# Quarter normalisation and three-product fp32r experts in a six-layer decoder kernel

**Profiler page.** The page is one execution under the profiler, slowest core; times in us unless marked ns, Lnnn a source line. Parts: engine busy times, 40 slices in busy tenths (PEclk is TensorE's granted clock), DMA queues, the critical chain, the costliest instruction groups (busy, mean ns, idle before and its releaser), DMA issues. The chain is left out here.

```text
span 1762.6 us, 21228 instructions
## 1 busy us (share of the span) xinstructions
PE 1455.1 (83%) x6565; PEld 872.9 (50%) x6565; DVE 911.2 (52%) x1756; ACT 543.7 (31%) x1011; POOL 679.5 (39%) x961
## 2 busy tenths in 40 slices
PE   7999999999999788999699886668589973199950
PEld 4565556555555674454466532224345433077740
DVE  4665566556655457554440379982665533011125
ACT  3444544454444323334322230004314331022100
POOL 3777777877788414000200114552400002500024
PEclk9999999999999889999799888779899995599985
DMA  3331222122213318420000000000433102333323
GB/s 88 80 88 40 54 53 50 42 49 54 53 38 87 106 50 139 96 38 2 1 0 0 1 1 0 1 0 1 112 46 48 20 1 72 122 104 124 98 63 110
DMA packets 73605, 93.82 MB, mean 53 GB/s; under 512 B 15025, under 2 KB 50882, under 8 KB 73154
## 3 DMA queue, kind: packets, MB, share of 16 engines
q1 hardware_dynamic: 70034, 84.30, 19.5%
q0 software_dynamic: 3072, 8.39, 1.5%
q10 hardware_dynamic: 432, 0.26, 0.0%
HBM read 46.00 MB, written 16.91 MB: 36 GB/s over the span
## 5 line engine op out<-in xcount | busy, mean ns | idle before, releaser
L710 ACT ACTIVATE x_tok<-mla_banks 128x512 f32<-128x512 f32 (+3 forms) x384 | 168.7, 489 | 296.7 <-PE mla_banks L603 287.3
L485 POOL TENSOR_TENSOR mla_sums_by_key<-mla_sums_by_key,x_tok 128x512 f32<-128x512 f32 (+3 forms) x256 | 225.4, 902 | 25.3 <-POOL x_tok L462 11.8
L619 PE MATMUL mla_banks<-x_tok,mla_v_tok 128*64 128x512 f32 (+3 forms) x768 | 145.7, 500 | 22.8 <-POOL x_tok L462 22.4
L783 DVE TENSOR_REDUCE mla_part_max<-mla_banks 128x1 f32<-128x512 f32 (+3 forms) x256 | 132.6, 579 | 59.8 <-PE mla_banks L545 33.9
L602 PE MATMUL mla_banks<-mla_q_split,mla_k_high 128*128 128x512 f32 (+3 forms) x384 | 147.6, 392 | 0.5 <-DMA mla_q_and_shift<-mla_shift_rows 0.2
L1298 ACT ACTIVATE x_scratch<-x_banks 128x512 f32<-128x512 f32 x160 | 90.7, 599 | 136.2 <-PE x_banks L1224 102.2
L603 PE MATMUL mla_banks<-mla_q_and_shift,mla_k_low_and_one 128*128 128x512 f32 (+3 forms) x384 | 130.4, 348 | 0.0
L1359 DVE TENSOR_REDUCE x_neg_max<-x_banks 128x2 f32<-128x308 f32 x256 | 105.9, 471 | 36.7 <-PE x_banks L1191 36.6
L1693 PE MATMUL gla_acc<-gla_q_state,gla_collect 128*128 128x512 f32 x128 | 84.9, 798 | 47.2 <-POOL gla_q_state L1769 47.0
L1769 POOL TENSOR_TENSOR gla_q_state<-gla_state,gla_q_chan 128x1024 f32<-128x1024 f32 x32 | 77.1, 2410 | 112.3 <-DVE gla_state L1890 112.3
L1148 POOL TENSOR_TENSOR x_tok<-x_tok,x_bias_out 128x1024 f32<-128x1024 f32 x8 | 19.0, 2375 | 258.9 <-PE x_banks L1232 258.9
(11 more groups left out here) (264 smaller groups left out, 2991.9 us busy)
## 6 DMA issues: line engine op xcount, KB each, us to landing
mla_k_high<-mla_k_high SPq DMA_DIRECT2D x64, 128.0 KB, 2.3
mla_q_and_shift<-mla_q_split SPq DMA_DIRECT2D x64, 128.0 KB, 2.3
mla_inv_sum<-mla_inverse_sums SPq DMA_DIRECT2D x32, 256.0 KB, 3.9
x_q_stack<-x_chan_high SPq DMA_DIRECT2D x64, 128.0 KB
moe_w<-in_moe_w SPq DMA_DIRECT2D x16, 512.0 KB, 6.3
rows_by_expert<-zeros SPq DMA_DIRECT2D x10, 512.0 KB, 4.1
moe_x_expert<-rows_by_expert SPq DMA_DIRECT2D x8, 640.0 KB, 4.9
results_by_expert<-moe_y_expert SPq DMA_DIRECT2D x8, 640.0 KB, 4.2
```

Of the source, the lines that this page charges most:

```text
L485: nc.gpsimd.tensor_tensor(so_far, before, pT[:, slot + h, 0:n], ALU.add).then_inc(add_done, 1)
L619: done = nc.tensor.matmul(outp[HEAD[h], BANK - n:], v[:, half * SEQ_TILES + j, h, :], pT[:, slot + h, 0:n], start=(j == 0), stop=(j == QT ...
L710: nc.scalar.activation(pT[:, c % PR, 0:n], ring_t[:, c % TR, 0:n], ACT.Exp).then_inc(exp_done, 1)
L783: nc.vector.tensor_reduce(dst, side_bank(at)[:, 0:size], AX, ALU.max, negate=True).then_inc(n_free, 1)
```

**Old kernel.**

| what | us |
|---|---|
| median of 3 runs (1761.41 to 1766.51) | 1763.82 |
| profiled execution: own time / span in the trace | 1764.63 / 1762.6 |
| PE, DVE, ACT, POOL busy | 1455.1, 911.2, 543.7, 679.5 |
| experts, first transpose to last down tile added | 1535.8 to 1699.3 |
| Gelu of an up block, 384 / 256 columns (ACT) | 0.58 / 0.47 |
| rounding of 128x1024 to fp32r, latent attention (ACT) | 1.05 |
| subtraction of 128x1024, latent attention (DVE) | 1.22 |
| cross-attention 1: last statistics to last transposed copy | 1452.78 to 1464.91 |
| scaling of a tile / transposes of one normalisation | 0.41 / 6.2 |

**Task.**

```python
def _layernorm(x, axis=-1, eps=1e-05):
    m = jnp.mean(x, axis=axis, keepdims=True)
    v = jnp.var(x, axis=axis, keepdims=True)
    return (x - m) / jnp.sqrt(v + eps)
# x = _layernorm(x + layer(x)) after each of:
# latent attention, cross-attention 0, LoRA feed-forward,
# gated linear attention, cross-attention 1, mixture of experts
# the experts: E = 8, each token to its K = 2 best, capacity 640 rows, D = 256, F = 512
# y[e] = gelu(x_rows[e] @ w1[e] + b1[e]) @ w2[e] + b2[e]
```

**Patch.** Statistics, power and scaling now go by quarters of four tiles. After latent attention, the LoRA layer and gated linear attention they stay in the block of their own. Cross-attention takes them into its side work (with the transposes and a copy by VectorE), and the expert layer into its gather loop, with the final store. Each expert product becomes three fp32r products of rounded parts and remainders: ScalarE rounds weights, tokens and hidden values, VectorE subtracts to get the remainders. Transposes of the next expert's tokens stand between down tiles, and the loop over experts is written out. The diff is cut.

```diff
+QUARTERS = 4
+QUARTER = TILES // QUARTERS
+def quarter_statistics(core, dve, nth, g):
+    nc = core.nc
+    s_dve, var_ready = core.ln_sems[0], core.ln_sems[1]
+    mine = slice(g * QUARTER, (g + 1) * QUARTER)
+    for t in range(g * QUARTER, (g + 1) * QUARTER):
+        last = nc.vector.bn_aggr(core.mean_var[:, t, :], core.stats[:, t, :])
+    last.then_inc(s_dve, 1)
+    dve.wait_ge(s_dve, QUARTERS * nth + g + 1)
+    nc.vector.tensor_scalar(core.var_eps[:, mine], core.mean_var[:, mine, 1], EPS, None, ALU.add).then_inc(var_ready, 1)
+def quarter_power(core, pool, nth, g):
+    nc = core.nc
+    var_ready, rstd_ready = core.ln_sems[1], core.ln_sems[2]
+    mine = slice(g * QUARTER, (g + 1) * QUARTER)
+    pool.wait_ge(var_ready, QUARTERS * nth + g + 1)
+    nc.gpsimd.tensor_tensor(core.rstd[:, mine], core.var_eps[:, mine], core.minus_half[:, mine], ALU.pow).then_inc(rstd_ready, 1)
+def quarter_scaled(core, dve, nth, g):
+    nc = core.nc
+    rstd_ready, x_ready = core.ln_sems[2], core.ln_sems[3]
+    dve.wait_ge(rstd_ready, QUARTERS * nth + g + 1)
+    for t in range(g * QUARTER, (g + 1) * QUARTER):
+        nc.vector.tensor_scalar(core.x[:, t, :], core.x[:, t, :], core.mean_var[:, t, 0:1],
+                                core.rstd[:, t:t + 1], ALU.subtract, ALU.mult).then_inc(x_ready, 1)
...
-            step = Links(dve, s_dve, nth)
-            for t in range(TILES):
-                last = nc.vector.bn_aggr(core.mean_var[:, t, :], core.stats[:, t, :])
-            step.after(last)
-            nc.vector.tensor_scalar(core.var_eps[:, :], core.mean_var[:, :, 1], EPS, None, ALU.add).then_inc(var_ready, 1)
-            dve.wait_ge(rstd_ready, nth + 1)
-            for t in range(TILES):
-                nc.vector.tensor_scalar(core.x[:, t, :], core.x[:, t, :], core.mean_var[:, t, 0:1],
-                                        core.rstd[:, t:t + 1], ALU.subtract, ALU.mult).then_inc(x_ready, 1)
+            for g in range(QUARTERS):
+                quarter_statistics(core, dve, nth, g)
+            for g in range(QUARTERS):
+                quarter_scaled(core, dve, nth, g)
...
-        if g > 0 and s in (3, 6, 9, 12):
-            out.append(("y_chan", g - 1, (3, 6, 9, 12).index(s)))
-        if g > 0 and s in (5, 8, 11, 14):
-            out.append(("out", g - 1, (5, 8, 11, 14).index(s)))
+        if g > 0 and s in (3, 5, 8, 11):
+            out.append(("y_chan", g - 1, (3, 5, 8, 11).index(s)))
+        if g > 0 and s in (6, 9, 12, 14):
+            out.append(("out", g - 1, (6, 9, 12, 14).index(s)))
+        if g > 0 and s in (18, 19):
+            out.append(("x_chan", g - 1, s - 18))
         if g + 2 < GROUPS and s in (4, 5):
...
+                if g > 0:
+                    quarter_power(core, pool, core.nth, g - 1)
+            quarter_power(core, pool, core.nth, GROUPS - 1)
...
+                elif what == "x_chan":
+                    for t in range(QT):
+                        pe.wait_ge(core.ln_sems[3], TILES * core.nth + g * QT + t + 1)
+                        done = nc.tensor.transpose(bank[:, t * P:(t + 1) * P], core.x[:, g * QT + t, a * P:(a + 1) * P], core.ident[:, :])
...
+                elif what == "x_chan":
+                    dve.wait_ge(n_done, n + 1)
+                    done = nc.vector.tensor_copy(core.xT[:, a, columns(g)], bank)
...
-                    nc.vector.bn_stats(core.stats[:, t, :], core.x[:, t, :])
+                    step.after(nc.vector.bn_stats(core.stats[:, t, :], core.x[:, t, :]))
+                    if a == QT - 1:
+                        quarter_statistics(core, dve, core.nth, g)
...
+                    if g > 0 and s == 16:
+                        quarter_scaled(core, dve, core.nth, g - 1)
...
+            for e in range(E):
+                m = e % PER
+                if e + PER < E:
+                    sp.wait_ge(tp_done, (e + 1) * TPS)
+                    sp.dma_start(xe[:, m, :, :], rows[e + PER]).then_inc(x_loaded[m], 16)
+                    sp.wait_ge(w_split, 2 * (e + 1))
+                    sp.wait_ge(gelu_done, (e + 1) * UPS)
+                    sp.dma_start(w1[:, m, :, :], d["moe_w1"][e + PER].rearrange("(k p) n -> p k n", p=P)).then_inc(w_loaded[m], 16)
+                    sp.dma_start(w2[:, m, :, :], d["moe_w2"][e + PER].rearrange("(k p) n -> p k n", p=P)).then_inc(w_loaded[m], 16)
+                    sp.dma_start(b1[:, m, :], d["moe_b1_cols"][e + PER]).then_inc(w_loaded[m], 16)
+                sp.wait_ge(dn_copied, (e + 1) * CT)
+                sp.dma_start(results[e], ye[:, m, :, :]).then_inc(stored[m], 16)
+            o = core.out.rearrange("b (t p) c -> p (b t) c", p=P)
+            for g in range(QUARTERS):
+                sp.wait_ge(core.ln_sems[3], TILES * core.nth + QUARTER * (g + 1))
+                sp.dma_start(o[:, QUARTER * g:QUARTER * (g + 1), :],
+                             core.x[:, QUARTER * g:QUARTER * (g + 1), :]).then_inc(core.ln_sems[6], 16)
+            sp.wait_ge(core.ln_sems[6], 16 * QUARTERS)
...
+            def transposes(e, n):
+                m, k = e % PER, n % KT
+                lo, hi = PARTS[n // KT]
+                pe.wait_ge(x_loaded[m], 16 * (e // PER) + 16)
+                wait(pe, tp_split, e * TPS + n - 1)
+                for t in range(lo, hi):
+                    last = nc.tensor.transpose(tp[:, n % 2, (t - lo) * P:(t - lo + 1) * P],
+                                               xe[:, m, t, k * P:(k + 1) * P], core.ident[:, :])
+                last.then_inc(tp_done, 1)
+            def up_part(e, q):
+                m, (lo, hi) = e % PER, PARTS[q]
+                pe.wait_ge(tp_split, e * TPS + (q + 1) * KT)
+                pe.wait_ge(w_split, 2 * e + 1)
+                for f in range(FT):
+                    n = e * UPS + q * FT + f
+                    wait(pe, gelu_done, n - 2)
+                    for k in range(KT):
+                        for w, x in (w1_high, xe_high), (w1_high, xe_low), (w1_low, xe_high):
+                            last = nc.tensor.matmul(up[:, n % 3, 0:(hi - lo) * P], w[:, m, k, f * P:(f + 1) * P], x[:, m, k, lo * P:hi * P],
+                                                    start=(k == 0 and w is w1_high and x is xe_high), stop=(k == KT - 1 and w is w1_low))
+                    last.then_inc(up_done, 1)
+            def down_tile(e, t):
+                m, n = e % PER, e * CT + t
+                q = 0 if t < PARTS[0][1] else 1
+                pe.wait_ge(h_split, e * UPS + (q + 1) * FT)
+                pe.wait_ge(w_split, 2 * e + 2)
+                wait(pe, dn_copied, n - 1)
+                for f in range(FT):
+                    for h, w in (h_high, w2_high), (h_high, w2_low), (h_low, w2_high):
+                        done = nc.tensor.matmul(dn[:, n % 2, 0:D], h[:, f, t * P:(t + 1) * P], w[:, m, f, :],
+                                                start=(f == 0 and h is h_high and w is w2_high), stop=(f == FT - 1 and h is h_low))
+                done.then_inc(dn_done, 1)
+            for n in range(TPS):
+                transposes(0, n)
+            for e in range(E):
+                for q in range(len(PARTS)):
+                    up_part(e, q)
+                for t in range(CT):
+                    down_tile(e, t)
+                    if e + 1 < E and t < TPS:
+                        transposes(e + 1, t)
...
+            def round_weights(e, which):
+                m = e % PER
+                act.wait_ge(w_loaded[m], 48 * (e // PER) + 48)
+                if which == 0:
+                    wait(act, up_done, (e - PER + 1) * UPS)
+                    nc.scalar.copy(w1_high[:, m, :, :], w1[:, m, :, :]).then_inc(w_rounded, 1)
+                else:
+                    wait(act, dn_done, (e - PER + 1) * CT)
+                    nc.scalar.copy(w2_high[:, m, :, :], w2[:, m, :, :]).then_inc(w_rounded, 1)
+            def round_x(e, n):
+                m, k = e % PER, n % KT
+                lo, hi = PARTS[n // KT]
+                wait(act, up_done, (e - PER + 1) * UPS)
+                act.wait_ge(tp_done, e * TPS + n + 1)
+                nc.scalar.copy(xe_high[:, m, k, lo * P:hi * P], tp[:, n % 2, 0:(hi - lo) * P]).then_inc(x_rounded, 1)
+            for which in range(2):
+                round_weights(0, which)
+            for n in range(TPS):
+                round_x(0, n)
+            for e in range(E):
+                m = e % PER
+                for q, (lo, hi) in enumerate(PARTS):
+                    for f in range(FT):
+                        n = e * UPS + q * FT + f
+                        act.wait_ge(up_done, n + 1)
+                        if q == 0 and f == 0:
+                            wait(act, dn_done, e * CT)
+                            wait(act, h_split, e * UPS)
+                        nc.scalar.activation(hidden[:, f, lo * P:hi * P], up[:, n % 3, 0:(hi - lo) * P],
+                                             ACT.Gelu, bias=b1[:, m, f:f + 1]).then_inc(gelu_done, 1)
```

(183 more changed lines are left out.)

**Predicted.** Experts were taken as bound by TensorE, normalisations as chains through VectorE, GpSimd and TensorE. Savings of 13 (experts), 6 (end), 3 twice (cross-attentions) and about 2 for each of three normalisations made 31 us; forecast 1735 us, range 1717 to 1754.

**After the run.** Run time went down by 2.8%.

The changed kernel takes 1714.81 us (median of 4 runs, 1711.52 to 1716.93) against 1764.87 us, a ratio of 0.9717 with a 95% interval of 0.9695 to 0.974. The profiled execution took 1716.93 us, its span is 1715.2 us. The experiments stand beside seven more runs of the kernel before, with a median of 1763.85 us; an eighth, slow one of 6746.94 us is left out of it.

What follows compares the result with a forecast made beforehand.

Steps and rivals of the forecast that it cites:

- Experts, 13 us predicted: Expert layer: period falls from about 20.4 us to 18.7 us, 8 times 1.7 us, 13 us saved.
- the expert's period of 18.7 us: Expert loop, one start of the up products to the next: 16.4 us if TensorE never waited, 18.7 us with waits.
- Its 14.4 us of products: Expert's up and down products on TensorE: each falls to 7.2 us, from 8.8 us and 8.9 us.
- the transposes, set at 2 us in a row: Expert's token transposes on TensorE: 2 us per expert, added to the products to make 16.4 us.
- the waits, put at 2.3 us: Expert loop: TensorE waits on ScalarE's Gelus and roundings and VectorE's second-weight subtraction, lifting 16.4 us to 18.7 us.
- Price of three products: Expert products: three fp32r products begin every 0.36 us, against about 0.44 us for one fp32 product of 256 columns.
- The wait on rounding and subtraction: Experts: up blocks cost ScalarE Gelu plus rounding; VectorE subtracts second weights (1.22 us) before emptying the first down tile.
- The path to a slower time: Rounding and subtraction set the expert's period at 22 us (13 us lost), quarters give nothing: 1777 us; slower 0.08.
- The prediction's 8.7 us for Gelus and roundings: ScalarE per expert: each up block costs a Gelu (0.58 or 0.47 us) and a rounding of nearly that length.
- Cross-attentions, 3 us each predicted for tail less stream: Each cross-attention loses about 7.5 of its 12.1 us tail but takes in 4.6 us of transposes: 3 us saved, twice.
- Normalisations left alone, 6 us predicted: Three normalisations gain about 2 us each, if a power of 4 columns is about a quarter of one of 16.
- The end, 6 us predicted: Last statistics to finish: 16 us becomes 7 us, less 2 to 3 us for powers between gathers; 6 us saved.

**Why the time fell further than predicted.**

The main cause of the gain is the order of the work, more than the cheaper products. Two reorderings save about 25 us of the 47.4 us by which the traces differ: the experts' new order took 13.4 us with the products left in fp32, and the new places of the cross-attentions' side work took 11.6 us by themselves (1763.85 to 1752.21 us). The three products took another 9.9 us. By the stages of the traces, the quarters are worth about 17 us after what they cost inside the cross-attentions and the gather, and the router and the LoRA layer gave back about 6 us.

The forecast's parts add up to 31 us (1733 us), not to the 29 us of the 1735 us that it states. Two of them hold the miss: the experts, 10.3 us short, and the cross-attentions, 16.7 us measured where 6 us were forecast.

- **Experts, 13 us predicted, 23.3 us measured.** The step that failed is the expert's period of 18.7 us, which became 17.15 us. Its 14.4 us of products came to 14.6 us, but two terms were too large: the transposes, set at 2 us in a row, cost about 1.1 us between down tiles, and the waits, put at 2.3 us, were 1.45 us. The prediction put its 13 us down to the products, which gave 9.9 us. The other 13.4 us are the order's: with fp32 products in the new order the period was already 18.35 us, as a first down tile no longer waits for all Gelus (0.6 us), no transpose waits for a copy (0.4 us), and the transposes cost 0.5 us less, together 1.5 us of the 1.8 us that the order took off a period. The 20.4 us that the prediction started from was also the longest but one of seven periods; the others were 20.0 to 20.1 us, the first 21.3 us.
- **Price of three products.** The rate was right: three begin every 0.36 us for 256 columns, against 0.43 us for an fp32 product, or 0.83 of its time. The Trainium skill, "FP8 and Floating Point Precision", section "TensorE Precision Notes", counts a true fp32 product as four passes. Three single passes would by that take three quarters, an estimate; this trace shows 0.83.
- **The wait on rounding and subtraction.** This was right in kind and place: a down tile waits 1.05 us for VectorE at the second weight matrix, an up block 0.4 us for ScalarE. The path to a slower time, with rounding setting the period at 22 us, did not come: ScalarE was busy for 10.7 us and VectorE for 10.0 us of an expert's 17.15 us. The prediction's 8.7 us for Gelus and roundings was too large, as one of 384 columns took 1.04 us and one of 256 columns 0.81 us, 7.4 us for eight.
- **Cross-attentions, 3 us each predicted for tail less stream.** The tails fell from 13.2 and 12.9 us to 6.0 us each, by 7.3 and 6.9 us for the 7.5 us forecast. The transposes in the stream were set at 4.6 us, and the normalisation taken into it cost 3.7 and 5.4 us. The failed step is a term left out, and so put at nothing: the diff moves each projection's transposes ahead of the projection before it. That lets the last four tiles of each stage follow each other every 1.3 us instead of 3.5 us. At a granted clock of 1.00 the old places took 2.6 us per tile; the rest came from 0.50, to which the clock had fallen in the kernel before. The row for it could be read before: VectorE sat 2.3 us ahead of each of these additions, waiting for TensorE. The Trainium skill says in "TensorE: Matmul & The Clock Gate", section "Loop structure matters more than you think", that the loop nest decides whether matmuls keep the higher clock. The tails agree as far as the same products in other places had 1.00 instead of 0.50.
- **Normalisations left alone, 6 us predicted, 7.3 us measured** (2.9, 1.3 and 3.1 us). The sum came out near for another reason than the one given: a power of 4 columns took 1.05 us, more than a third of the 2.92 us of 16 and not a quarter, but all four ran beside VectorE's work, and the scalings began without a wait.
- **The end, 6 us predicted, 4.7 us measured.** From the last statistics on 8.2 us were saved (8.3 us for 16.5 us), and the gather grew by 3.4 us, where 2 to 3 us were forecast. The last gather was issued 2.5 us later after the first than before, about 2 us of it at the two powers that stand between gathers, and the last addition waited 1.0 us longer after that issue.
- **Not foreseen: the router gives back 3.9 us and the LoRA layer 1.7 us.** The router's 64 products took 13.8 us at a granted clock of 0.50 instead of 9.9 us, of which the first 4.3 us had 1.00; a product takes 0.11 us at 1.00 and 0.21 us at 0.50. In the kernel before the clock came back to 1.00 during the 32 transposes of the tail, 2.5 us ahead of the router; in the changed kernel only 8 transposes are left at the end of the tail, and the clock fell to 0.50 2.6 us ahead of the router and stayed there. The LoRA layer used to begin 2.0 us after the clock had come back to 1.00, and now has 0.50 for its first 3.3 us. With 24 more transposes ahead of the router its products had 1.00 for 1.2 us and took 12.7 us. What makes the clock fall during the router stays open.

**What to carry to other kernels.**

Read a diff for moved lines as well as for new operations: a changed slot in a list of side work or a transposition put between products can be worth as much as a cheaper product, and is priced from the waits of the rows that it touches. Where a chain of small products alternates with another engine, a second item in flight shortens the wait (2.6 to 1.3 us per tile here, at the same clock). Such a chain ran at either level of the clock in these traces, so price it at both, and look at what level a shorter tail leaves to the stage behind it. Three fp32r products pay for an fp32 one only by about a sixth of its time, so the rounding beside them has to stay off TensorE's path.

**What the runs showed of the hardware.**

The granted clock fell from 1.00 to 0.50 while TensorE was occupied with the router's products of 8 columns: 4.3 us after they began in the kernel before, and 1.2 us after they began with 24 transposes put ahead of them, though it had been at 1.00 in the 5 us ahead. TensorE's record was busy for all of the 11 us at 0.50 that followed there. A power on GpSimd of a 128x4 tile took 1.05 us and of a 128x16 tile 2.92 us; by the line through both, an estimate, about 0.4 us of it does not depend on the width, and a column adds 0.16 us.
